# Block pairs share Toeplitz products in tiles 1 to 12 of a convolution, and several smaller pieces of the kernel are reordered

### Which function is being tuned?

```python
def s4(u, ...):                       # L = 4096
    K = _s4_kernel(Lambda, p, q, B, Ct, step, L)
    n = 2 * L
    y = irfft(rfft(u, n=n) * rfft(K, n=n), n=n)[..., :L]   # causal convolution
    return y + D[0] * u

def ffn(x, weight, bias, gate_w, in_channel_scale, out_channel_scale):
    routing = softmax(x @ gate_w.T, axis=1)                # 8 experts
    in_scale, out_scale = routing @ in_channel_scale, routing @ out_channel_scale
    return x * in_scale @ sign(weight).T * out_scale + bias

x = x + s4(layernorm(x), ...)
x = x + ffn(layernorm(x), ...)
x = x + attention(layernorm(x), ...)  # QKV, causal softmax over 2 positions, projection
x = x + ffn(layernorm(x), ...)
```

### What was edited?

Tiles 1 to 12 (`SHARED`) compute the part of outputs 2a and 2a+1 that comes from earlier pairs of input blocks of 512 in another way. A pair sum goes through the plain table once (unit "sum"), is copied out of PSUM by ScalarE and added by GpSimd to both stretches of x; the even output adds one block's products with a difference table `tdn`, the odd one those of the other block with `tup`. The two blocks of the diagonal pair are done as before. GpSimd builds the six difference tables once and the pairs' sums of the inputs in every tile.

Beside it, the input scales are laid out so that two neighbouring groups of 512 channels lie on different row groups of TensorE, and the matmuls of two groups alternate where they are issued together. In the kernel generation two elementwise operations go to GpSimd. The slots and waits of the QKV weights, the end transposes of tiles 11 to 15, the row loads of the projection, the last weight sums, and the loop order of the last FFN unit are changed, and several semaphores are merged.

The diff, cut: renamed or merged semaphores and the allocation of semaphores are left out, and smaller parts of the same kind.

```diff
@@ -28,7 +28,7 @@
 
 CONVB = (0, 1, 5, 2, 3)
 RINGP = (9, 3, 0, 1, 2, 5, 6, 7, 8, 4)
-WASLOT = (6, 7, 8, 4, 5, 0, 1, 2)
+WASLOT = (6, 7, 8, 4, 5, 1, 2, 0)
 TB1, TB2, LG = (6, 7), (4, 5), 6
 OSLOT = (4, 5, 6, 7, 0, 1, 2, 3)
 
...
@@ -152,6 +152,12 @@
     g.sig = [at(f"sig{k}", Q + 2048 * k, [128, 512], F32) for k in range(2)]
     g.prod = [at("prod0", Q + 4096, [128, 512], BF16), at("prod1", S + 1024, [128, 512], BF16)]
     g.wsum = [at("wsum0", 13 * 8192, [128, D], BF16), at("wsum1", 15 * 8192, [128, D], BF16)]
+    E0 = 12 * 8192
+    g.tdn = [at(f"tdn{d}", E0 + 1792 * d, [128, 896], BF16) for d in range(3)]
+    g.tup = [at(f"tup{d}", E0 + 1792 * (3 + d), [128, 896], BF16) for d in range(3)]
+    g.part = [at(f"part{k}", E0 + 10752 + 2048 * k, [128, 512], F32) for k in range(2)]
+    g.pair = [at("pair0", Q, [128, 512], BF16), at("pair1", Q + 1024, [128, 512], BF16),
+              at("pair2", E0 + 14848, [128, 512], BF16)]
     g.wtmp = at("wtmp", 11 * 8192, [128, 1024], F32)
     g.kg_x = at("kg_x", 0, [128, 2048], F32)
     g.kg_y = at("kg_y", 8192, [128, 2048], F32)
...
@@ -264,6 +270,32 @@
     return g
 
 
+SHARED = range(1, 13)
+
+
+def conv_uses():
+
+    out = []
+    for i in range(NI):
+        for og in range(NOG):
+            out.append((i, "out", og))
+            if i in SHARED and og in (1, 3, 5):
+                out.append((i, "sum", og // 2 + 1))
+    return out
+
+
+def shared_count(i, a):
+
+    return 3 * (i - 1) + a
+
+
+CONV = conv_uses()
+
+
+def conv_bank(i, kind, k):
+    return CONVB[(CONV.index((i, kind, k)) + 4) % 5]
+
+
 def bfv(g, bank, lo, n):
     return g.PB[bank][:].bitcast(BF16)[:, lo:lo + n]
 
...
@@ -336,9 +368,9 @@
 
 
 def in_bank(kk, gi):
-    if gi % 2 == 0 or kk == 14 or kk > 15:
+    if gi % 2 == 0 or kk == 14 or 16 <= kk < 24:
         return 7
-    return 6 if kk == 15 else 4
+    return 6 if kk >= 15 else 4
 
 
 def tile2(j):
...
@@ -540,18 +575,19 @@
     e.wait_ge(g.s_bn, 128)
     e.wait_ge(g.s_fin, 64)
     load_bias(16)
-    for M in range(128, 133):
+    for M in range(128, 136):
         load_r(M)
+    ahead = 136
     for M in range(128, 256):
         og, i = r_index(M)
         k = row_buf(M)
         e.wait_ge(g.s_ep, M + 1)
         e.dma_start(out=g.r_scr.ap()[i, og], in_=g.rch[k][:]).then_inc(g.s_st[k], 16)
-        if M >= 131:
-            slot_stored(M - 3)
-            e.wait_ge(g.s_bn, M - 2)
-        if M + 5 < 260:
-            load_r(M + 5)
+        while ahead <= min(M + (8 if M % 16 in (3, 7) and M < 240 else 5), 259):
+            slot_stored(ahead - 8)
+            e.wait_ge(g.s_bn, ahead - 7)
+            load_r(ahead)
+            ahead += 1
     for M in range(253, 256):
         slot_stored(M)
     e.wait_ge(g.s_bn, 256)
...
@@ -574,7 +610,25 @@
 def pool_prog(e, g):
     e.dma_start(out=g.gate_sb[:], in_=g.gate_pk.ap()).then_inc(g.s_ldp, 16)
     for q in range(4):
-        e.dma_start(out=g.ics4[32 * q:32 * q + 8, :], in_=g.ics.ap()[:, q * 1024:(q + 1) * 1024]).then_inc(g.s_ldp, 16)
+        e.dma_start(out=g.ics4[32 * q:32 * q + 8, :].rearrange("x (a c) -> x a c", a=2),
+                    in_=bass.AP(g.ics, q * 512, [[D, 8], [2048, 2], [1, 512]])).then_inc(g.s_ldp, 16)
+
+    def add_squares(c):
+        cols = slice(c * FQ, (c + 1) * FQ)
+        e.wait_ge(g.k_sq, c + 1)
+        e.tensor_add(g.kg_xx[:, cols], g.kg_xx[:, cols], g.kg_yy[:, cols]).then_inc(g.k_ad, 1)
+
+    def divide_x(c):
+        cols = slice(c * FQ, (c + 1) * FQ)
+        e.wait_ge(g.k_rc, c + 1)
+        e.wait_ge(g.k_xy, c + 1)
+        e.tensor_mul(g.kg_x[:, cols], g.kg_x[:, cols], g.kg_xx[:, cols]).then_inc(g.k_dx, 1)
+
+    add_squares(0)
+    for c in range(NFQ):
+        if c + 1 < NFQ:
+            add_squares(c + 1)
+        divide_x(c)
 
     def load_ocs(w):
         if w >= 2:
...
@@ -590,6 +644,27 @@
         og, gr = divmod(m, 8)
         e.wait_ge(g.s_sg, m + 1)
         e.dma_start(out=g.w_sgn.ap()[og, gr], in_=g.sgn[m % RING][:]).then_inc(g.s_sd[m % RING], 16)
+
+    e.wait_ge(g.k_toep, 8)
+    for d in range(3):
+        lo = 1024 * (d + 1) - 384
+        e.tensor_sub(g.tdn[d][:], g.ttoep[:, lo - 512:lo + 384], g.ttoep[:, lo:lo + 896]).then_inc(g.s_td, 1)
+        e.tensor_sub(g.tup[d][:], g.ttoep[:, lo + 512:lo + 1408], g.ttoep[:, lo:lo + 896]).then_inc(g.s_td, 1)
+    for i in SHARED:
+        t = g.lnT[i % 2]
+        if i > 1:
+            e.wait_ge(g.s_ps, 3 * (i - 1))
+        for b in range(3):
+            if b % 2 == 0:
+                e.wait_ge(g.s_tr[b // 2], 16 * (ln1_event(i) + 1))
+            e.tensor_add(g.pair[b][:], t[:, 1024 * b:1024 * b + 512], t[:, 1024 * b + 512:1024 * b + 1024]).then_inc(g.s_pp, 1)
+        for a in range(1, 4):
+            n = shared_count(i, a)
+            e.wait_ge(g.s_pc, n)
+            e.wait_ge(g.s_xs, 2 * i + a // 2 + 1)
+            for og in (2 * a, 2 * a + 1):
+                x = g.xb[xbuf(i)][:, og * 512:(og + 1) * 512]
+                e.tensor_add(x, x, g.part[n % 2][:]).then_inc(g.s_pa, 1)
 
     for m in range(128):
         og, gr = divmod(m % 64, 8)
...
@@ -627,11 +702,11 @@
         if n == 0:
             e.wait_ge(g.s_acc, 120)
         elif n < 4:
-            e.wait_ge(g.s_wf1, 7 * 15 + 2 * n)
+            e.wait_ge(g.s_wf, 7 * 15 + 2 * n)
         elif n == 4:
             e.wait_ge(g.s_acc, 128)
         elif n < 8:
-            e.wait_ge(g.s_lq1, 24)
+            e.wait_ge(g.s_lq, (20, 21, 24)[n - 5])
         else:
             fh, fhalf = divmod(n - 8 if n < 13 else n - 5, 2)
             if fhalf == 0:
...
@@ -676,16 +751,18 @@
             for q in range(RING - 5):
                 weight_sum(q)
         if n >= RING:
-            weight_sum(n - 5)
+            weight_sum(n - 5 if n < 60 else 2 * n - 65 if n < 62 else n - 3)
+        if 60 <= n < 62:
+            weight_sum(2 * n - 64)
         if n == RING:
             load_ocs(16)
             load_ocs(17)
             e.wait_ge(g.s_sc, 64)
             for q in range(4):
-                e.dma_start(out=g.ics4[32 * q:32 * q + 8, :],
-                            in_=g.ics.ap()[:, q * 1024:(q + 1) * 1024]).then_inc(g.s_ldg, 16)
-
-    for n in range(59, 64):
+                e.dma_start(out=g.ics4[32 * q:32 * q + 8, :].rearrange("x (a c) -> x a c", a=2),
+                            in_=bass.AP(g.ics, q * 512, [[D, 8], [2048, 2], [1, 512]])).then_inc(g.s_ldg, 16)
+
+    for n in range(61, 64):
         weight_sum(n)
 
     for m in range(128):
...
@@ -766,7 +843,16 @@
 
     def ln2(i):
         rstd(g.s_var2, i + 1, 8 * i, g.lnst)
+        if i + 1 in SHARED:
+            part_copy(i + 1, 1)
         normalise_x(i, 8 * i, g.lnst, ln2_event(i))
+
+    def part_copy(i, a):
+        n = shared_count(i, a)
+        e.wait_ge(g.s_ps, n)
+        if n > 2:
+            e.wait_ge(g.s_pa, 2 * (n - 2))
+        e.copy(g.part[n % 2][:], PB[conv_bank(i, "sum", a)][:]).then_inc(g.s_pc, 1)
 
     def route_exp(kk):
         e.wait_ge(g.s_nm, kk + 1)
...
@@ -791,7 +877,11 @@
     scale_x(1)
     for i in range(1, 15):
         ln2(i - 1)
+        if i in SHARED:
+            part_copy(i, 2)
         ln1(i + 1)
+        if i in SHARED:
+            part_copy(i, 3)
         route_exp(i - 1)
         scale_x(i + 1)
         route_copy(i - 1, i - 1)
...
@@ -1042,16 +1132,15 @@
     step(e.tensor_mul(sq(g.vt[:]), a_im, b_re))
     step(e.tensor_mul(sq(g.vg[:, 4:8]), a_re, b_im))
     step(e.tensor_sub(g.vg[:, 4:8], g.vg[:, 4:8], g.vt[:]))
-    e.tensor_scalar(g.vg[:, 8:12], g.vg[:, 0:4], -1.0, None, ALU.mult).then_inc(g.k_vg, 1)
+    e.tensor_scalar(g.vg[:, 8:12], g.vg[:, 0:4], -1.0, None, ALU.mult).then_inc(g.k_at, 1)
 
     for c in range(NFQ):
         cols = slice(c * FQ, (c + 1) * FQ)
-        e.wait_ge(g.k_sq, c + 1)
-        step(e.tensor_add(g.kg_xx[:, cols], g.kg_xx[:, cols], g.kg_yy[:, cols]))
-        step(e.reciprocal(g.kg_xx[:, cols], g.kg_xx[:, cols]))
+        e.wait_ge(g.k_ad, c + 1)
+        e.reciprocal(g.kg_xx[:, cols], g.kg_xx[:, cols]).then_inc(g.k_rc, 1)
+        e.wait_ge(g.k_rc, c + 1)
         e.wait_ge(g.k_xy, c + 1)
-        e.tensor_mul(g.kg_x[:, cols], g.kg_x[:, cols], g.kg_xx[:, cols]).then_inc(g.k_dd, 1)
-        e.tensor_mul(g.kg_y[:, cols], g.kg_y[:, cols], g.kg_xx[:, cols]).then_inc(g.k_dd, 1)
+        e.tensor_mul(g.kg_y[:, cols], g.kg_y[:, cols], g.kg_xx[:, cols]).then_inc(g.k_dy, 1)
 
     n_b1 = Tally()
 
...
@@ -1127,7 +1216,9 @@
         n = 8 * i + og + 1
         e.wait_ge(g.s_cv, n)
         e.wait_ge(g.s_xs, 2 * i + og // 4 + 1)
-        e.tensor_add(x, x, PB[CONVB[(n - 1) % 5]][:]).then_inc(g.s_ce, 1)
+        if i in SHARED and og >= 2:
+            e.wait_ge(g.s_pa, 6 * (i - 1) + og - 1)
+        e.tensor_add(x, x, PB[conv_bank(i, "out", og)][:]).then_inc(g.s_ce, 1)
         e.wait_ge(g.s_ce, n)
         e.bn_stats(g.st6[:, i * 48 + 6 * og:i * 48 + 6 * og + 6], x).then_inc(g.s_b1, 1)
         n_b1.up()
...
@@ -1156,8 +1247,9 @@
     for i in range(NI):
         for og in range(NOG):
```

(137 more changed lines are left out.)

49 lines of the change are left out of this document (23 added, 26 removed).

### Where does the old version spend its time?

The page is one execution under the profiler, slowest core; times in us unless marked ns, Lnnn a source line. Parts: engine busy times, 40 slices in busy tenths (PEclk is TensorE's granted clock), DMA queues, the critical chain, the costliest instruction groups (busy, mean ns, idle before and its releaser), DMA issues.

```text
span 3945.9 us, 55839 instructions; the slowest of 8 cores (3925.5 to 3945.9 us)
## 1 busy us (share of the span) xinstructions
PE 3824.7 (97%) x20064; PEld 1786.2 (45%) x20216; DVE 1483.6 (38%) x2406; ACT 750.3 (19%) x968; POOL 553.2 (14%) x765
## 2 busy tenths in 40 slices
PE   5999999999999998999999999999999999999999
PEld 3555544444444444444444444444444444444444
DVE  5666654333434444001222222322355334432323
ACT  3444443333111104000000000000043111100000
POOL 0000001122111010000000024535500101011010
PEclk9999999999999998999999999999999999999999
DMA  5888878888544447444444456867764444343332
GB/s 149 197 198 200 201 161 184 184 198 185 184 152 155 152 147 221 70 79 75 75 74 74 75 106 162 183 170 176 201 213 140 143 147 153 121 121 113 115 122 96
DMA packets 365357, 579.07 MB, mean 147 GB/s; under 512 B 162050, under 2 KB 163394, under 8 KB 363042
## 3 DMA queue, kind: packets, MB, share of 16 engines
q1 hardware_dynamic: 271250, 314.15, 26.9%
q0 software_dynamic: 59536, 194.23, 25.9%
q10 hardware_dynamic: 34304, 67.12, 5.3%
HBM read 517.88 MB, written 151.00 MB: 170 GB/s over the span
## 4 chain that ended last, share of the span: by engine, by line
PE 87%; DMA 7%; DVE 2%; issue 2%; POOL 1%; ACT 1%; SPq 0%; ACTq 0%; DVEq 0%; POOLq 0%
PE PB L1509 42%; PE PB L1583 19%; PE PB L1479 11%; PE PB L1704 10%; DMA rch<-r_scr 4%; PE PB L1443 2%; DMA rq<-r_scr 2%; PE PB L1523 1%; PE PB L1458 1%; POOL wtmp L651 1%; DMA ring<-wffn_pk 1%; DVE rch L1304 0%; PE PB L1723 0%; ACT lnb L850 0%; DVE rch L1193 0%
## 5 line engine op out<-in xcount | busy, mean ns | idle before, releaser
L1509 PE MATMUL PB<-sgn,act 128*128 128x512 fp8e4 x6144 | 1365.8, 380 | 1.9 <-DVE act L1153 1.0
L1509 PEld LDWEIGHTS PB<-sgn,act 128*128 128x128 bf16 x6144 | 586.8, 98 | 703.2 <-issue 21.1
L1583 PE MATMUL PB<-act,wa 128*128 128x512 bf16 x3584 | 780.1, 379 | 1.6 <-DMA wa<-wqkv_pk 1.4
L1583 PEld LDWEIGHTS PB<-act,wa 128*128 128x128 bf16 x3584 | 350.6, 98 | 424.7 <-issue 3.5
L1479 PE MATMUL PB<-ttoep,lnT 128*128 128x512 bf16 (+3 forms) x2243 | 464.6, 362 | 7.5 <-ACT ttoep L790 2.7
L1704 PE MATMUL PB<-ring,act 128*128 128x512 bf16 x1999 | 453.3, 384 | 16.6 <-DVE rch L1304 13.4
L1509 PE MATMUL PB<-half,act 128*128 128x512 fp8e4 x2048 | 454.7, 381 | 0.0
L1186 DVE TENSOR_TENSOR PB<-PB,osc 128x512 f32<-128x512 f32 x256 | 177.7, 694 | 584.6 <-PE PB L1509 584.6
L806 ACT CAST osc<-PB 128x512 bf16<-128x512 f32 x250 | 129.9, 595 | 1174.2 <-PE PB L1458 1174.2
L1479 PEld LDWEIGHTS PB<-ttoep,lnT 128*128 128x128 bf16 x2304 | 218.6, 98 | 247.5 <-issue 7.6
L1704 PEld LDWEIGHTS PB<-ring,act 128*128 128x128 bf16 x2048 | 199.3, 99 | 253.8 <-issue 25.7
(11 more groups left out here) (143 smaller groups left out, 2142.8 us busy)
## 6 DMA issues: line engine op xcount, KB each, us to landing
rch<-r_scr SPq DMA_DIRECT2D x384, 256.0 KB, 4.5
r_scr<-rch SPq DMA_DIRECT2D x256, 256.0 KB, 4.7
wa<-wqkv_pk POOLq DMA_DIRECT2D x112, 512.0 KB, 5.1
xb<-x_in SPq DMA_DIRECT2D x16, 2048.0 KB, 12.5
r_scr<-xb SPq DMA_DIRECT2D x128, 256.0 KB, 3.5
ring<-wffn_pk POOLq DMA_DIRECT2D x64, 512.0 KB, 14.1
rh<-r_scr ACTq DMA_DIRECT2D x32, 1024.0 KB, 6.5
rq<-r_scr ACTq DMA_DIRECT2D x64, 512.0 KB, 6.0
```

Of the source, the lines that this page charges most:

```text
L1509: mm = e.matmul(PB[b][:], z[:, c * 128:(c + 1) * 128], w[:, cc * 512:(cc + 1) * 512], start=(c == 0), stop=(c == CH - 1))
L1583: mm = e.matmul(PB[a_order(h, hp) % 6][:], g.wa[a_slot(n)][:, cc * 128:(cc + 1) * 128], mov, start=(c == 0), stop=(c == CH - 1))
```

### How long did it take before?

| | before |
|---|---|
| time, median of 3 runs | 3961.13 us (3950.86 to 4429.96) |
| profiled execution, its time | 3947.47 us |
| its span, slowest core | 3945.9 us (3925.5 to 3945.9 over the cores) |
| TensorE matmul busy | 3824.7 us, 97% of the span |
| VectorE, ScalarE, GpSimd busy | 38%, 19%, 14% |
| granted TensorE clock, mean of a core | 0.991 to 0.995 |
| 100 to 500 us (convolution): TensorE, VectorE, ScalarE, GpSimd busy | 396.1, 271.7, 182.7, 0 us |
| DMA in the same stretch | 80.46 MB, 201 GB/s |

### What was predicted before the run?

TensorE was taken to bound the kernel, with DMA limiting the shortened tiles; 53 (tiles 1 to 12) + 13 (other input scales) + 4 (tail) + 15 (waits) = 85 us, so 3961 becomes about 3874 us, range 3835 to 3912.

### Faster or slower?

Change in run time: -2.5%.

The change makes the kernel faster: 3855.5, 3850.8 and 3845.4 us, against 3961.1, 3950.9 and 3940.5 us before. The ratio is 0.9746, with a 95% interval of 0.9700 to 0.9792. (On this program one die sometimes gets a lower granted clock for part of a run; such runs are in no row of numbers here, and of one experiment, with half of x loaded, only the six cores count that kept their clock in the convolution.) The profiled execution took 3855.54 us, its slowest core 3854.0 us.

A forecast was written before the change was run, and what follows sets the result against it.

The forecast's parts named there:

- 13 was added: Input scales outside tiles 1 to 12: cheaper matmuls there were to give 13 us of the sum.
- Fewer matmuls, held back by the DMA: Convolution tiles 1 to 12: 288 fewer matmuls save 64 us, input scales 17; with DMA staying, 53 us arrive, not 80.
- fit beside this: Convolution tiles: GpSimd's nine short adds a tile, about 1.1 us each, fit beside the expected 27.3 us tile.
- The tile without limits: Convolution tiles 1 to 12: TensorE alone would need 31.7 - 5.3 - 1.4 = 25.0 us a tile.
- Input scales at 45 ns, 32 us in all: Input-scale matmuls: alternating two row groups brings 88 to about 45 ns for some 736, 32 us, 17 in tiles 1 to 12.
- A 4 us hold of tile 1: Convolution start: GpSimd's six difference tables, about 1.9 us each, may hold tile 1 for 4 us; shorter kernel generation repays it.
- 4 forecast: End of the kernel: a shorter tail gives 4 us.
- 15 us of waits between stages: Waits before the transposes (27.2 us) and the projection's matmuls (16.6): the new order should return some 15 us.

### Why was the prediction right?

The kernel was forecast 85 us faster, at 3874 us, within 3835 to 3912 us. It took 3845 to 3856 us, about 100 us less than before (ratio 0.9746, 0.9700 to 0.9792), which lies in the range and 15 us beyond the forecast gain. The main cause is the convolution, 49.4 of the 94.4 us in the mean of the cores: with the 288 shared-out matmuls put back and all else kept, the kernel took 3890 us, so sharing is worth 40 us. The rest comes from the input scales' layout, the projection's row loads and small pieces.

The forecast's own sum has a slip: 3961 less 85 is 3876, not 3874. The 2 us are those of the input scales, of which 32 less 17 is 15, while 13 was added.

- **Fewer matmuls, held back by the DMA.** The forecast was 64 us for 288 matmuls and 17 for the input scales of tiles 1 to 12, of which 53 would arrive, because the DMA would then fill the tile. These tiles gave 46 us (381.2 to 335.1), and the whole convolution 49.4 (516.0 to 466.6), some 75 us of matmuls having gone from it. The part held back in these tiles came out near the forecast, some 26 for 28 us, but the reason was half the story. The queue of loads, stores and transposes rose from 76.5% to 91.4% busy in the middle of the stage, and TensorE waited 7 to 17 us for transposed inputs, by core. Loading half of x ended those waits and gave 9 us; keeping GpSimd's adds off x, so that VectorE need not wait for them, gave 7 us; both together gave 21.9 us and a stage of 444.7. So two chains of nearly equal length hold the tile: the DMA of the inputs, and ScalarE's copy with GpSimd's add ahead of VectorE, which makes the routing weights late (TensorE waited 2.2 to 4.9 us for them by core, and 10.5 on one that had been at 3.6 once the DMA was relieved). Each hides the other. No run tells the copy's share of that chain from the add's. That GpSimd's nine short adds a tile "fit beside this" was the step that failed: by busy time they do, but VectorE waited 43.5 us for them from 120 to 405 us on the slowest core.
- **The tile without limits.** It was put at 25.0 us, from 5.3 us for its 24 matmuls and 1.4 for its input scales. With both waits taken away it took 25.9 in the middle: the matmuls start 216 ns apart, 5.2 us for 24, and the input scales gave 0.9.
- **The clock.** The granted clock in that stretch was 0.97 to 0.99 by core, where it had been 1.00 before, and it was 1.00 again in the run in which the waits had gone. As an estimate, 0.01 to 0.03 of 285 us is 3 to 8 us of the loss. It comes with those waits and is not a cause of its own.
- **Input scales at 45 ns, 32 us in all.** The cost per matmul was mis-sized: busy time over count gave 88 ns before and 63 after over all of them (90.4 and 64.9 us for 1024), so 25.5 us, and 49 ns each in the convolution. The mechanism was named wrongly in one point. Alternating two groups of channels is not needed: with one group after the other the line cost 65.8 us and the kernel the same time. With the old layout, all eight matmuls of a pair on one row group, it cost 84.4 us. The last 6 us to the 90.4 lie in the second FFN, where eight tiles issued groups of four one at a time before and two together after. The Trainium skill, page "TensorE: Matmul & The Clock Gate", section "Why this matters for your kernels", says that small matmuls on different row groups run at the same time; the trace agrees: eight of them took 0.55 us on one row group and 0.33 us on two.
- **What it was worth where.** The new layout gives the convolution 11.7 us when its tiles do not share and 2.0 us when they do, nearly all of it in tiles that do not. A gain on TensorE beside waits of TensorE is mostly lost, and the forecast had counted for that.
- **The tables and the start.** A 4 us hold of tile 1 for GpSimd's six difference tables was thought possible; the tables took 1.88 us each, and TensorE shows no wait for them. The kernel generation, reckoned to pay for that hold, gave 4.5 us. The stretch from the last matmul's start to the end went from 7.3 to 4.4 us (4 forecast).
- **15 us of waits between stages.** Of 27.2 us ahead of the transposes and 16.6 ahead of the projection's matmuls, 15 were to return. The sum was right by one term alone. The transposes' waits stayed (27.2 to 25.7 us), and the projection's 16.6 us became 0.1. Its stage fell by 14.4 us; with the old row loads it rose by 11.0 again, and the cores spread.
- **Not forecast:** the first FFN with QKV became 10.0 us shorter (4.8 and 10.8 less, 5.6 more). Neither the run without sharing nor the one with the row loads, the input scales and the last loop put back undid it (1757 and 1759 us for both stages, 1756 after, 1766 before), and no run tells which piece did it. The traces show two parts. In the first half TensorE's waits for VectorE's rows, ahead of the output scales, went from 4.5 to 0.7 us on the slowest cores. The transposes of tile 11 moved from the FFN into QKV, and waits for ScalarE's rows ahead of transposes with them: on one core 8.7 us of these in the second half became none, and 6.4 us in QKV became 14.5.

### What carries over to other kernels?

When work is taken from an engine that was always busy, find the next limits in the same stage first, and count the waits as well as the busy shares: here a queue at 76%, 91% after, and a chain of short operations on three engines, each 39 to 77% busy there after, took some 25 of 75 us. To find out whether two limits are stacked, take each away alone and then both: 9, 7 and 22 us say what neither run alone does. A term that repairs waits may be worth more in the time of the slowest core than in the mean: with the old row loads, the old layout of the input scales and the old last loop the mean span rose by 27 us and the time by 43.

### What did the runs show of the hardware?

- Eight input-scale matmuls (8 rows, 128 columns) take 0.55 us on one row group and 0.33 us when four use one group and four another, whether they alternate or not (0.328 and 0.338 us in the median). Four on one row group alone take 0.325 us, so the other four cost next to nothing.
- When the program issues four on one row group and then four on another, they still start in turns: the fourth issued was the seventh to start, in all 736 cases. The Trainium skill, page "TensorE: Matmul & The Clock Gate", section "Step-by-step: what each phase is for", says that matmuls stay in program order and only weight loads are pulled ahead, where row groups do not conflict. The trace differs for matmuls on different row groups, and the measurement decides.
- Full matmuls of 128x512 in a row start 216 ns apart at a granted clock of 1.00. Busy time over count is 222 ns in long runs and 237 ns in the runs of 4 to 12 on the difference tables (68.3 us for 288), as it holds the end of each run: it overstates what short runs cost the engine.
- The DMA transposes of `lnT` landed after a median of 4.4 us and at most 5.3 us before, and of 5.1 and 10.3 us after, on the slowest cores, with the queue at 82 and 92% busy from 100 to 400 us; of those issued in that stretch alone the medians are 4.4 and 7.4 us.
- A GpSimd multiply of 128x512 f32 in the kernel generation took 1.79 us on average, while the adds of the same size into x took 1.27 us.
